# Attention weights and outputs transposed by DMA instead of on TensorE

**Profiler page.** One profiled execution on the slowest core, in us unless ns is written; L12 is line 12 of the kernel. 1 busy time (PEld: TensorE's weight loads), 2 busy tenths in 40 slices (PEclk: granted clock), 3 DMA queues, 4 the chain that ended last, 5 costly groups with the idle time before them and its releaser, 6 DMA issues.

```text
span 2390.8 us, 45975 instructions; the slowest of 8 cores (2383.5 to 2390.8 us)
## 1 busy us (share of the span) xinstructions
PE 2123.7 (89%) x16928; PEld 1251.6 (52%) x16928; DVE 1325.0 (55%) x2965; ACT 884.9 (37%) x1064; POOL 199.7 (8%) x271
## 2 busy tenths in 40 slices
PE   1779999999999999999999999669999999786997
PEld 0445665665665665575575575444444444343543
DVE  0127777777777768768777777770000001454186
ACT  0014444444444444444444544550000000555222
POOL 3002001111111101101101101000000000000000
PEclk8899999999999999999999999768999999898998
DMA  9945224333333323224323232723344344673173
GB/s 170 166 73 76 41 41 72 49 50 56 56 59 63 50 44 65 45 43 75 57 48 58 46 58 41 173 93 62 71 75 84 71 73 86 244 272 153 57 292 163
DMA packets 61928, 213.38 MB, mean 89 GB/s; under 512 B 33680, under 2 KB 33680, under 8 KB 51216
## 3 DMA queue, kind: packets, MB, share of 16 engines
q0 software_dynamic: 23952, 117.98, 30.2%
q1 hardware_dynamic: 37760, 92.48, 11.3%
HBM read 291.70 MB, written 53.48 MB: 144 GB/s over the span
## 4 chain that ended last, share of the span: by engine, by line
PE 73%; ACT 9%; DVE 6%; issue 6%; DMA 4%; another core or an unknown queue 1%; DVEq 0%; POOL 0%; ACTq 0%; PEldq 0%; SPq 0%; POOLq 0%
PE pb L451 16%; PE pp L345 16%; PE pp L335 9%; PE pp L341 8%; PE pt L390 5%; ACT PT L761 5%; PE pb L513 5%; PE pS L369 4%; PE po L404 4%; PE ph L491 2%; DMA X<-xk 2%; ACT E L751 2%; DVE E L616 1%; DMA x1scr<-xz 1%
## 5 line engine op out<-in xcount | busy, mean ns | idle before, releaser
L761 ACT COPY PT<-pt 128x1024 bf16<-128x1024 bf16 (+3 forms) x384 | 306.2, 797 | 603.4 <-PE pt L390 507.5
L345 PE MATMUL pp<-X,wb 128*128 128x512 bf16 x1984 | 489.4, 380 | 1.4 <-DVE Q L574 1.4
L451 PE MATMUL pb<-wo,OTr 128*128 128x512 bf16 x1792 | 390.3, 381 | 1.7 <-PEq L308 1.7
L582 DVE TENSOR_REDUCE Cm<-pS 128x64 f32<-128x1024 f32 (+3 forms) x384 | 354.0, 949 | 34.6 <-PE pS L372 23.7
L751 ACT ACTIVATE E<-pS,ngm 128x1024 bf16<-128x1024 f32 (+3 forms) x384 | 332.9, 904 | 63.3 <-DVE ngm L590 63.1
L341 PE MATMUL pp<-X,wb 128*128 128x512 bf16 x1024 | 259.2, 388 | 73.7 <-DMA X<-xk 38.2
L616 DVE TENSOR_TENSOR E<-E,M 128x1024 bf16<-128x1024 bf16 (+1 forms) x320 | 281.7, 905 | 62.4 <-ACT E L751 59.6
L451 PEld LDWEIGHTS pb<-wo,OTr 128*128 128x128 bf16 x1792 | 175.8, 98 | 216.0 <-issue 9.7
L345 PEld LDWEIGHTS pp<-X,wb 128*128 128x128 bf16 x1984 | 183.3, 98 | 173.2 <-issue 4.6
L390 PE MATMUL pt<-identb,E 128*128 128x128 bf16 x2304 | 199.3, 225 | 82.0 <-ACT PT L761 63.8
L335 PE MATMUL pp<-wb,X 128*128 128x128 bf16 x4096 | 255.1, 219 | 2.0 <-issue 2.0
(11 more groups left out here) (90 smaller groups left out, 1876.8 us busy)
## 6 DMA issues: line engine op xcount, KB each, us to landing
wb<-wall POOLq DMA_DIRECT2D x94, 512.0 KB, 8.1
wo<-wop POOLq DMA_DIRECT2D x32, 1024.0 KB, 8.3
X<-xk POOLq DMA_DIRECT2D x32, 512.0 KB, 72.9
xz<-xo SPq DMA_DIRECT2D x8, 2048.0 KB, 9.9
x1scr<-xz SPq DMA_DIRECT2D x6, 2048.0 KB, 12.0
Y<-x1scr SPq DMA_DIRECT2D x6, 2048.0 KB, 12.7
y<-Y SPq DMA_DIRECT2D x6, 2048.0 KB, 6.3
abscr<-ap POOLq DMA_DIRECT2D x8, 1024.0 KB, 18.1
```

The costliest lines, as they stand in the source:

```text
L345: ins = te.matmul(bank[:], w[:, ch * 128:(ch + 1) * 128], own, start=(ch == 0), stop=(ch == 31))
L451: ins = te.matmul(t.pb[u][:], t.OTr[:, u, hh, :], t.wo[hh // 8][:, (hh % 8) * 512:(hh % 8 + 1) * 512], start=(hh == 0), stop=(hh == 31))
L582: v.tensor_reduce(t.Cm[:, a * 64:a * 64 + width // 16], t.pS[(HALF[n] + a) % 2][:, 0:width].rearrange("p (c k) -> p c k", k=16), AX.X, ALU ...
L761: sc.copy(t.PT[k % 3][:, 0:nt * 128], t.pt[:, 0:nt * 128]).then_inc(s["pt_ev"], 1)
```

**Starting point.**

| what | value |
|---|---|
| time, median of 3 runs | 2392.84 us (2391.06 to 2392.99) |
| profiled execution, its own time | 2392.35 us |
| its span, slowest core | 2390.8 us |
| spans of the 8 cores | 2383.5 to 2390.8 us |
| busy over the span: TensorE, VectorE, ScalarE, GpSimd | 2123.7, 1325.0, 884.9, 199.7 us |
| busy from 800 to 1400 us (attention): TensorE, VectorE, ScalarE | 563.1, 455.1, 291.1 us |
| granted TensorE clock from 800 to 1400 us | 1.00 |
| share of the 16 DMA engines' time from 800 to 1400 us | 0.32 |

**Reference program.**

```python
# x: (4, 2048, 4096); 32 heads of 128, 8 key/value heads
q, k = rope(x @ wq.T), rope(x @ wk.T)
v = x @ wv.T
scores = einsum('bhqd,bhkd->bhqk', q, k) / sqrt(128)
masked = where(causal, scores, NEG)
chunk_max = masked.reshape(b, 32, s, s // 16, 16).max(-1)
_, topk_idx = top_k(chunk_max, 8)
...
final = where(causal & (tok_mask | init_mask | recent_mask), scores, NEG)
out = einsum('bhqk,bhkd->bhqd', softmax(final), v)
x = layernorm(x + out.reshape(b, s, 4096) @ wo.T)
x = layernorm(x + ffn(x))
```

**Change tried.** Each step's masked weights are transposed by one DMA from `E` to `PT`, issued by SyncE, and each head's outputs by one DMA from `Osb` to `OT` (or `OTr`). TensorE's transposes and ScalarE's copies of them are gone, with the PSUM bank `pt`; its place is taken by a third bank `pp` for the projections. The scaling of the outputs goes from VectorE to ScalarE. `PT` has two buffers, one for each parity of the step, as `E`, and the exponentials of step n wait for the transpose of step n-2. The projections are fed in two pieces per step instead of up to three.

```diff
-        t.PT = [sb(f"PT{j}", [128, 1024], BF16) for j in range(3)]
+        t.PT = [sb("PT0", [128, 16, 128], BF16), sb("PT1", [128, 8, 128], BF16)]
-        t.OT = sb("OT", [128, OWN], BF16)
+        t.OT = sb("OT", [128, NUNIT, 128], BF16)
...
-        t.pp = [s.enter_context(nc.psum_tensor(f"pp{j}", [128, 512], F32)) for j in range(2)]
-        t.pt = s.enter_context(nc.psum_tensor("pt", [128, 1024], BF16))
+        t.pp = [s.enter_context(nc.psum_tensor(f"pp{j}", [128, 512], F32)) for j in range(3)]
...
-def pe_weights(te, t, s, n, g):
...
-    for k in range(nt):
-        ins = te.transpose(t.pt[:, k * 128:(k + 1) * 128], t.E[n % 2][:, (kt0 + k) * 128:(kt0 + k + 1) * 128],
-                           t.identb[:])
-    ins.then_inc(s["t_mm"], 1)
...
 def pe_output(te, t, s, n):
-    te.wait_ge(s["pt_ev"], T_AT[n, ng - 1] + 1)
+    te.wait_ge(s[f"pt_in{n % 2}"], 16 * (n // 2 + 1))
...
-def dve_output(v, t, s, n):
+def dve_inverse(v, t, s, n):
     v.wait_ge(s["av_mm"], n + 1)
+    if n:
+        v.wait_ge(s["o_ev"], n)
     v.reciprocal(t.rz[:], t.po[:, 128:129]).then_inc(s["rz_ok"], 1)
-    v.wait_ge(s["rz_ok"], n + 1)
...
-    v.tensor_scalar(t.Osb[:, i * 128:(i + 1) * 128], t.po[:, 0:128], t.rz[:, 0:1], None,
-                    ALU.mult).then_inc(s["o_ev"], 1)
...
 def act_exp(sc, t, s, n):
     i = _unit(n)
     sc.wait_ge(s["ngm_ok"], n + 1)
+    if n >= 2:
+        sc.wait_ge(s[f"pt_in{n % 2}"], 16 * (n // 2))
...
-def act_weights(sc, t, s, n, g):
...
-    sc.copy(t.PT[k % 3][:, 0:nt * 128], t.pt[:, 0:nt * 128]).then_inc(s["pt_ev"], 1)
+def act_output(sc, t, s, n):
+    i, hh = _unit(n), n // NUNIT
+    sc.wait_ge(s["rz_ok"], n + 1)
+    if n % 8 == 0 and hh:
+        sc.wait_ge(s["ot_tr"], 16 * hh)
+    sc.activation(t.Osb[:, i * 128:(i + 1) * 128], t.po[:, 0:128], AF.Copy,
+                  scale=t.rz[:, 0:1]).then_inc(s["o_ev"], 1)
...
+    for n in range(NSTEP + 3):
+        if n % 8 == 1 and n >= 9:
+            sp_head(sp, t, s, n // 8 - 1)
+        if n < NSTEP:
+            sp_weights(sp, t, s, n)
+        if n % 8 == 2 and 10 <= n < 8 * NSPILL + 10:
+            hh = n // 8 - 1
+            sp.wait_ge(s["ot_tr"], 16 * (hh + 1))
+            sp.dma_start(out=t.oscr[:, :, hh, :], in_=t.OT[:]).then_inc(s["o_out"], 16)
+        if n == 8 * NSPILL + 11:
+            sp_outputs(sp, t, s)
...
+def sp_weights(sp, t, s, n):
+
+    i = _unit(n)
+    if i == 0:
+        sp.wait_ge(s["exp_ok"], HALF[n + 1])
+    else:
+        sp.wait_ge(s["p_ok"], MULT[n + 1])
+    if n >= 2:
+        sp.wait_ge(s["av_mm"], n - 1)
+    sp.dma_start_transpose(out=t.PT[n % 2][:, 0:2 * (i + 1), :],
+                           in_=t.E[n % 2][:, 0:256 * (i + 1)]).then_inc(s[f"pt_in{n % 2}"], 16)
+
+
+def sp_head(sp, t, s, hh):
+
+    sp.wait_ge(s["o_ev"], 8 * (hh + 1))
+    if hh >= NSPILL:
+        sp.wait_ge(s["p_mm"], len(JOBS))
+        sp.dma_start_transpose(out=t.OTr[:, :, hh, :], in_=t.Osb[:]).then_inc(s["ot_tr"], 16)
+    else:
+        if hh:
+            sp.wait_ge(s["o_out"], 16 * hh)
+        sp.dma_start_transpose(out=t.OT[:], in_=t.Osb[:]).then_inc(s["ot_tr"], 16)
```

More of the change, by code:

```diff
@@ L34, in _halves @@
     return [min(1024, 256 * (i + 1) - 1024 * a) for a in range(1 if i < 4 else 2)]
-def _groups(i):
-    nt = 2 * (i + 1)
-    return [(8 * a, min(8, nt - 8 * a)) for a in range((nt + 7) // 8)]
 def _mids(i):
@@ L55 @@
 HALF = _sums([len(_halves(_unit(n))) for n in range(NSTEP)])
-GROUP = _sums([len(_groups(_unit(n))) for n in range(NSTEP)])
 MULT = _sums([len(_mids(_unit(n))) + (1 if _unit(n) else 0) for n in range(NSTEP)])
 MASKED = _sums([1 if _unit(n) else 0 for n in range(NSTEP)])
[L61 to L82, removed]
 def _jobs():
@@ L127, in _plan @@
     for n in range(NSTEP + 3):
-        row = [0, 0, 0]
+        row = [0, 0]
         if n < NSTEP:
-            two = n > 0 and len(_groups(_unit(n - 1))) == 2
-            shares = (0.4, 0.3, 0.3) if two else (0.5, 0.5, 0.0)
             jobs_here = 5.0 if n < 8 else 4.0
-            for p in range(3):
-                target += jobs_here * FEED_SHARE[_unit(n)] / total * shares[p]
+            for p in range(2):
+                target += jobs_here * FEED_SHARE[_unit(n)] / total / 2
                 while j < len(JOBS) and j + m / _count(JOBS[j][0]) < target - 1e-6:
@@ L294 @@
     + ["s_mm", "cm_ok", "t8_ok", "ngm_ok", "m01_ok", "wm_ok", "exp_ok", "p_ok",
-       "t_mm", "pt_ev", "av_mm", "rz_ok", "o_ev", "o_out"]
+       "pt_in0", "pt_in1", "av_mm", "rz_ok", "o_ev", "ot_tr", "o_out"]
     + ["ot_in", "xz_in0", "xz_in1", "wr_in"] + [f"wo_in{j}" for j in range(4)]
@@ L313, in pe_rotate @@
     te.wait_ge(s["kb_ok"], ROPES[j + 1])
-    te.matmul(t.pp[j % 2][:], t.rotb[:], t.kb[:], start=True, stop=True).then_inc(s["rot_mm"], 1)
+    te.matmul(t.pp[j % 3][:], t.rotb[:], t.kb[:], start=True, stop=True).then_inc(s["rot_mm"], 1)
 def pe_projection(te, t, s):
     for j, (kind, g, x, blk) in enumerate(JOBS):
-        bank = t.pp[j % 2]
+        bank = t.pp[j % 3]
         w = t.wq0 if blk == 2 else t.wb[blk % 2 if blk < 2 else (blk + 1) % 2]
@@ L323, in pe_projection @@
         turn = 1 if blk < 3 else (blk - 3) // 2 + 2
[L324 to L327, removed]
+        if j >= 3 and JOBS[j - 3][0] == "V":
+            te.wait_ge(s["v_ev"], VALS[j - 2])
+        if j >= 3 and JOBS[j - 3][0] != "V":
+            te.wait_ge(s["rope_ok"], ROPES[j - 2])
         for m in range(_count(kind)):
@@ L376, in pe_scores @@
         ins.then_inc(s["s_mm"], 1)
-def pe_weights(te, t, s, n, g):
[L381 to L388, removed]
-    for k in range(nt):
-        ins = te.transpose(t.pt[:, k * 128:(k + 1) * 128], t.E[n % 2][:, (kt0 + k) * 128:(kt0 + k + 1) * 128],
-                           t.identb[:])
-    ins.then_inc(s["t_mm"], 1)
 def pe_output(te, t, s, n):
     i, h = _unit(n), n // NUNIT
-    ng = len(_groups(i))
-    te.wait_ge(s["pt_ev"], T_AT[n, ng - 1] + 1)
+    te.wait_ge(s[f"pt_in{n % 2}"], 16 * (n // 2 + 1))
     if n % 32 == 0:
@@ L403, in pe_output @@
     for kt in range(2 * (i + 1)):
-        ins = te.matmul(t.po[:, 0:129], t.PT[(GROUP[n] + kt // 8) % 3][:, (kt % 8) * 128:(kt % 8 + 1) * 128],
+        ins = te.matmul(t.po[:, 0:129], t.PT[n % 2][:, kt, :],
                         t.V[(h // 4) % 2][:, kt, 0:129], start=(kt == 0), stop=(kt == 2 * i + 1))
@@ L419, in pe_program @@
             pe_scores(te, t, s, n)
[L420 to L426, removed]
         for m in range(FEED[n][0]):
             next(feed)
-        if 1 <= n <= NSTEP:
-            pe_weights(te, t, s, n - 1, 0)
         if 2 <= n < NSTEP + 2:
@@ L434, in pe_program @@
             next(feed)
[L435 to L439, removed]
     _arrive(te, s, 1)
@@ L593, in dve_choose @@
                                ALU.is_ge, ALU.max).then_inc(s["m01_ok"], 1)
-def dve_output(v, t, s, n):
-    i = _unit(n)
+def dve_inverse(v, t, s, n):
     v.wait_ge(s["av_mm"], n + 1)
+    if n:
+        v.wait_ge(s["o_ev"], n)
     v.reciprocal(t.rz[:], t.po[:, 128:129]).then_inc(s["rz_ok"], 1)
-    v.wait_ge(s["rz_ok"], n + 1)
-    if n % 8 == 0 and n >= 8:
-        v.wait_ge(s["t_mm"], OT_AT[n // 8 - 1] + 1)
-    v.tensor_scalar(t.Osb[:, i * 128:(i + 1) * 128], t.po[:, 0:128], t.rz[:, 0:1], None,
-                    ALU.mult).then_inc(s["o_ev"], 1)
 def dve_mask(v, t, s, n):
@@ L633, in dve_program @@
         if 2 <= n < NSTEP + 2:
-            dve_output(v, t, s, n - 2)
+            dve_inverse(v, t, s, n - 2)
         for j in _jobs_at(ROT_AT, n, 0, "KQ"):
@@ L638, in dve_program @@
             dve_mask(v, t, s, n)
-        for j in _jobs_at(ROT_AT, n, 1, "KQ") + _jobs_at(ROT_AT, n, 2, "KQ"):
+        for j in _jobs_at(ROT_AT, n, 1, "KQ"):
             dve_rope(v, t, s, j, False)
@@ L738, in act_projected @@
         sc.copy(t.V[g % 2][:, 4 * x:4 * x + 4, 0:128],
-                t.pp[j % 2][:].rearrange("p (b c) -> p b c", c=128)).then_inc(s["v_ev"], 1)
+                t.pp[j % 3][:].rearrange("p (b c) -> p b c", c=128)).then_inc(s["v_ev"], 1)
     else:
@@ L743, in act_projected @@
             sc.wait_ge(s["m1_ok"], ROPES[j])
-        sc.copy(t.kb[:], t.pp[j % 2][:]).then_inc(s["kb_ok"], 1)
+        sc.copy(t.kb[:], t.pp[j % 3][:]).then_inc(s["kb_ok"], 1)
 def act_exp(sc, t, s, n):
@@ L767, in act_program @@
     for n in range(NSTEP + 3):
[L768 to L777, removed]
         for j in _jobs_at(JOB_END, n, 0, "KVQ"):
             act_projected(sc, t, s, j)
-        if 1 <= n <= NSTEP:
-            act_weights(sc, t, s, n - 1, 0)
         if n < NSTEP:
             act_exp(sc, t, s, n)
+        if 2 <= n < NSTEP + 2:
+            act_output(sc, t, s, n - 2)
         for j in _jobs_at(JOB_END, n, 1, "KVQ"):
             act_projected(sc, t, s, j)
[L786 to L790, removed]
+    sc.wait_ge(s["o_ev"], NSTEP)
     _arrive(sc, s, 1)
@@ L924, in pool_program @@
             gp.dma_start(out=t.abscr[k], in_=t.ap[k] if k < 8 else t.bp[k - 8]).then_inc(s["cast"], 16)
```

(12 more changed lines are left out.)

**After the run.** New time over old: 1.0304, so slower.

| what | before | after |
|---|---|---|
| time, median | 2392.99 us | 2472.74 us |
| ratio, with its 95% interval | | 1.0304 (1.0266 to 1.0342) |
| profiled execution, its own time | 2392.35 us | 2469.47 us |
| its span, slowest core | 2390.8 us | 2467.9 us |
| spans of the 8 cores | 2383.5 to 2390.8 us | 2420.7 to 2467.9 us |

The change made the kernel 3% slower, where 7% faster was forecast.

A forecast was written before the change was run, and what follows sets the result against it. TensorE was taken to set the pace in the attention, busy 563 of 600 us. From 2393 us, 211 us of work and waits go and 40 us of new waits come, about 2222; predicted 2225 us, between 2165 and 2650.

The forecast's parts named there:

- Work taken off TensorE: In the attention, 2560 transposes leave TensorE, 143 us, and its waits of 58.6 and 9.8 us for ScalarE's copies go: together 211 us.
- nearly all on the path: The claim that nearly all of the 211 us taken off TensorE in the attention would shorten the kernel's time.
- Cost of one transposing DMA: Between mask and output matmul: 0.15 us per 128x128 block plus 3.1 us fixed, so 16 blocks take 5.5 us and fit 7.3.
- I leave 40 us for new waits: Allowance of 40 us for new waits after the change, added to 2393 - 211 to give about 2222 us.
- The way to the other side: Transposing DMA at a quarter of plain packets' rate, 8.5 us a step against 5.6, kernel near 3100 us; slower given 0.39.
- The third projection bank adds little: A third PSUM bank for projections gains little, as no wait for a projection bank is among TensorE's largest; no size given.

**Why the prediction was wrong.**

The forecast was 2225 us and the result 2472.74 (2469.5 by the median given with the result, which the differences below use). The main cause is that the transposing DMAs nearly stand still while bulk loads occupy the same 16 DMA engines, and TensorE stands still with them: the longest such wait up to the last projection was 12.23 us, with projection matmuls queued behind it. Moving 16 unrelated casts (1 MB each, from DRAM to DRAM) behind the attention brought the changed kernel from 2469.5 to 2377.5 us; loading the projection weights in pieces spread over the steps as well brought it to 2346.3. With the weights' transposing DMAs left out, in a single execution, it took 2300.8 us, so these DMAs cost 169 us in all, more than the 92 us by which that kernel is faster than the one before. From the first scores to the last projection it is the bulk loads alone that cost: with the casts moved and almost all weight loads left out TensorE waited for no transpose there, and that stretch took 1269 us, against 1268 without any transposing DMA.

- *Work taken off TensorE: 2560 transposes at 0.056 us, 143 us, and 68 us of waits for the transpose bank, "nearly all on the path".* The work and the waits did go, and the 143 us were about right: with the weights' transposing DMAs left out TensorE's busy time in the attention fell by 144 us (1335 to 1191). In the changed kernel it fell by 99 us only, as TensorE stood idle more and its granted clock was lower: 0.94 instead of 1.00 up to the last projection, 0.51 instead of 0.66 behind it. "Nearly all on the path" failed: even with no transposing DMA the kernel gained only 92 us of the 211. The transposes had filled the steps of the narrow query tiles. Between the scores of such a step and the end of its exponentials, when the score bank is free again, VectorE and ScalarE took 4.2 us in the step looked at after the change (3.6 us in a like one before); without transposes to do in that time TensorE's waits for exponentials rose from 26 to 148 us. With the projections' shares moved from the wide to the narrow steps these waits fell to 84 us and the time to 2269.6. The other parts of the change, the scaling on ScalarE and the two pieces of projections per step among them, were not put back one by one, so a share of theirs in these waits stays open.
- *Cost of one transposing DMA: 5.5 us for 16 blocks, by the packets of another store.* It was on the safe side: undisturbed, 16 blocks landed in 3.7 us and 2 blocks in 2.3. A DMA of that length does fit into the 7.3 us between the mask and the output matmul.
- *"I leave 40 us for new waits."* This is the step that failed most: 169 us stood in place of the 40. The prediction had seen that the weight loads hold the engines for 8.1 us at a time, which is longer than the 7.3 us, and left out the 1 MB casts, which in the kernel before took 13.6 and 15.0 us to land:

```profile
abscr<-bp POOLq DMA_DIRECT2D x8, 1024.0 KB, 13.6
...
abscr<-ap POOLq DMA_DIRECT2D x4, 1024.0 KB, 15.0
```

  TensorE's new waits were 182 us for transposes and 95 us more for exponentials (26 to 121). The mean share of the DMA engines (0.32 before) does not tell of this: with the weights loaded in pieces it was higher than with whole blocks (0.70 against 0.58) and the kernel faster. The Trainium skill states in "DMA: Bandwidth & Descriptors", section "Queues, rings and completion order", that a DMA engine takes turns between its queues at packet granularity. The trace agrees: in 18 us beside the first loads of the output projection's weights 410 packets of the transposes' queue went with 410 of the loads', and held 0.10 against 2.97 MB; alone, one transpose moved 0.52 MB within 3.7 us.
- *The way to the other side: the transposing DMA itself at a quarter of the rate, 3100 us.* The direction came true, the mechanism not: the DMA's own rate was no problem, and the loss was 77 us, not 700.
- *The third projection bank adds little.* No run tried it alone. No wait for a projection bank was among TensorE's largest before or after.

So two terms failed by about as much: of the 248 us between the sum, 2222, and the result, 129 are the DMAs' (169 instead of 40) and 119 the gain's (92 instead of 211). By this sum either one alone would have left the kernel faster than before.

The forecast direction was there to be had: with late casts, weights loaded in pieces and the moved shares the kernel that computes everything took 2270 us, 0.950 of the time before. From the first scores to the last projection it gained 160 us (1352 to 1192). From there to the last output matmul it lost 34 us (109 to 143): two waits for transposes of 23.44 and 19.48 us stand there, one beside the first loads of the output projection's weights, one behind the loads of the spilled outputs. Moving those loads was not tried.

**What to carry to other kernels.**

Before a DMA is put into a loop with a deadline, list every other DMA that can be in flight beside it and compare the longest landing time among them with the slack, not the mean share of the engines with 1; here the slack was 7.3 us and the loads and casts took 8 to 15. Casts and prefetches that cost nothing while TensorE waited for no DMA have to be moved or cut into pieces in the same change. And when work leaves an in-order engine, look for what that work had been covering: the rest of the plan was balanced around it and has to be spread anew.

**What the runs showed of the hardware.**

Transposing a 512 KB tile from SBUF to SBUF by one DMA took 3.7 us from issue to landing when nothing else ran, 1.4 us more than 64 KB, about 320 GB/s between the two (448 KB in 1.4 us). Beside bulk loads a transpose of 64 KB landed after 18.3 us and one of 448 KB after 28.5 us; beside the latter the queues of the transposes and of the loads sent 410 packets each in 18 us, the transposes' of at most 256 bytes. A 256-byte packet of a transpose took 0.018 us (median), a 4 KB packet of a weight load 0.32 us and a 32 KB packet of a cast from DRAM to DRAM 3.15 us. Behind a stall of 12.23 us TensorE's granted clock was 0.67 on average over the next 5.5 us; it had been 1.00 in the 12 us before, and was 1.00 in the 6 us after that.
